# Reductions across partitions by turns on TensorE, and a last stage without GpSimd

## What was changed

- The three all-reduces across partitions become: turn the per-partition values into rows on TensorE, reduce on VectorE, spread the result along a row, and turn it back into a column in PSUM.
- The high part of the projection weights is written by three ScalarE passes that scale as they read; the low part by three VectorE passes in place of one GpSimd pass. Their load is issued earlier. Two waits of TensorE for w_out move to where it is used.
- The first iteration's first turn of q and k comes later in VectorE's order, and so do the statistics of tile 1.
- PT holds 2 x 48 instead of 2 x 64 columns per pair, and ScalarE copies only those.
- The last stage: the clip is done in place on XNT with bounds of plus and minus gamma x CLIP / QB; ScalarE scales to the high part; VectorE scales and subtracts for the low part; the 12 matmuls of a tile fill 768 columns over two PSUM banks, in four sets of banks by turns; one addition per tile. GpSimd has no part in it.

The core of the diff:

```diff
-        PT = [sb(f"PT{i}", [P, 4, P]) for i in range(2)]
+        PT = [sb(f"PT{i}", [P, 4, 2 * S]) for i in range(2)]
...
+        pairs = [ctx.enter_context(nc.psum_tensor(n, [P, 2, 512], F32)) for n in ("psS", "psO", "psPC", "psA")]
+        psS = [pairs[0][:, i, :].rearrange("p (a b) -> p a b", b=SP2) for i in range(2)]
+        psO = [pairs[1][:, i, :] for i in range(2)]
+        psP = pairs[2][:, 0, :].rearrange("p (a b) -> p a b", b=P)
+        psC = pairs[2][:, 1, :]
+        psA = [pairs[3][:, i, :] for i in range(2)]
...
+        SUMS = {"weights": (11, 3), "mean": (0, 1), "gamma": (5, 1)}
+        ORDER = list(SUMS)
+        turned = psC[:, 0:P]
+        whole = psC[:, P:2 * P]
+
+        def pe_rows(pe, which):
+
+            at, n = SUMS[which]
+            if k := ORDER.index(which):
+                pe.wait_ge(row_all, k)
+            nc.tensor.transpose(turned[0:n, :], small[:, at:at + n], ident[:]).then_inc(row_mm, 1)
+
+        def pe_columns(pe, which):
+
+            n = SUMS[which][1]
+            pe.wait_ge(row_all, ORDER.index(which) + 1)
+            nc.tensor.transpose(whole[:, 0:n], spread[0:n, :], ident[0:n, 0:n]).then_inc(col_mm, 1)
+
+        def dve_across(dve, which, op):
+
+            n = SUMS[which][1]
+            k = ORDER.index(which)
+            dve.wait_ge(row_mm, k + 1)
+            nc.vector.tensor_reduce(small[0:n, 20:21], turned[0:n, :], AX.X, op).then_inc(row_red, 1)
+            dve.wait_ge(row_red, k + 1)
+            if k > 0:
+                dve.wait_ge(col_mm, k)
+            if op == ALU.max:
+                a = nc.vector.tensor_scalar(spread[0:n, :], turned[0:n, :], small[0:n, 20:21], None, ALU.max)
+            else:
+                a = nc.vector.tensor_scalar(spread[0:n, :], turned[0:n, :], 0.0, small[0:n, 20:21], ALU.mult, ALU.add)
+            a.then_inc(row_all, 1)
...
+                if (s, t) == (-1, 1):
+                    pe.wait_ge(wq_max, 2)
+                    pe_rows(pe, "weights")
+                    pe_columns(pe, "weights")
+                if (s, t) == (0, 4):
+                    pe.wait_ge(s_abs, 1)
+                    pe_rows(pe, "mean")
+                if (s, t) == (0, 6):
+                    pe_columns(pe, "mean")
...
-                    nc.scalar.activation(PT[un % 2][:], psP[:], ACT.Copy).then_inc(p_ev, 1)
+                    nc.scalar.activation(PT[un % 2][:].rearrange("p k (v s) -> p k v s", v=2),
+                                         psP.rearrange("p k (v s) -> p k v s", v=2)[:, :, :, 0:S], ACT.Copy).then_inc(p_ev, 1)
...
+                    dve_across(dve, "mean", ALU.add)
+                if (s, t) == (0, 7):
+                    dve.wait_ge(col_mm, 2)
+                    nc.vector.tensor_scalar(small[:, 2:3], whole[:, 0:1], 1.0 / (E * E), None, ALU.mult).then_inc(s_prep, 1)
...
-                if nxt and t == 4:
+                if nxt and cur and t == 4:
                     dve_turn(dve, n, p, 0)
                 if nxt and t == 4:
                     dve_project(dve, n, p, 2, 0)
                 if prev and t == 4:
                     dve_residual(dve, s - 1, 1)
-                if emb and t == 4:
+                if emb and t == (4 if cur else 5):
...
-        xs = [xp[i][:].rearrange("p k m -> p (k m)")[:, 0:KT * R * P] for i in range(2)]
-        xq = [O[:].rearrange("p s g -> p (s g)")[:, i * KT * R * P:(i + 1) * KT * R * P] for i in range(2)]
         xhl = [z[:].rearrange("p r e -> p (r e)").bitcast(F16).rearrange("p (w n) -> p w n", w=2) for z in (z1, z2)]
         wt = qp[0][:].rearrange("p j c -> p (j c)").bitcast(F16)[:, 0:KT * E].rearrange("p (k n) -> p k n", k=KT)
-        ybanks = [psS[0], psS[1], psP, psA[0], psA[1], psC]
-        ybank = [b[:].rearrange("p a b -> p (a b)") if len(b[:].shape) == 3 else b[:] for b in ybanks]
-
-        def quantised(eng, one):
-
-            for s in range(ST):
-                one(s, s % 2)
-
-        def first(s, n):
-
-            return s < n
+        ysets = [p[:].rearrange("p a b -> p (a b)")[:, 0:R * E] for p in pairs]
...
-                def mean():
-
-                    pool.wait_ge(s_abs, 1)
-                    nc.gpsimd.partition_all_reduce(small[:, 1:2], small[:, 0:1], P,
-                                                   bass.bass_isa.ReduceOp.add).then_inc(s_pool0, 1)
...
-                pool.wait_ge(wq_max, 4)
-                nc.gpsimd.partition_all_reduce(small[:, 17:20], small[:, 11:14], P,
-                                               bass.bass_isa.ReduceOp.max).then_inc(wq_all, 1)
-                pool.wait_ge(wq_all, 1)
...
-                pool.wait_ge(wq_hi, 1)
-                flat16 = wq16[:].rearrange("p w k n -> p w (k n)")
-                nc.gpsimd.tensor_tensor(flat16[:, 1, :], wq_in, flat16[:, 0, :], ALU.subtract).then_inc(wq_lo, 1)
-                iterations(pool, pool_iteration, mean)
-                pool.wait_ge(g_max, 1)
-                nc.gpsimd.partition_all_reduce(small[:, 6:7], small[:, 5:6], P, bass.bass_isa.ReduceOp.max).then_inc(g_all, 1)
-                pool.wait_ge(g_all, 1)
-
-                def pool_low2(s, b):
-
-                    pool.wait_ge(x_hi, s + 1)
-                    nc.gpsimd.tensor_tensor(xhl[b][:, 1, :], xq[b], xhl[b][:, 0, :], ALU.subtract).then_inc(x_lo, 1)
-
-                quantised(pool, pool_low2)
...
-                act.wait_ge(wq_sc, 7)
-                nc.scalar.activation(wq16[:].rearrange("p w k n -> p w (k n)")[:, 0, :], wq_in, ACT.Copy).then_inc(wq_hi, 1)
+                act.wait_ge(wq_sc, 3)
+                for g in range(3):
+                    nc.scalar.activation(wq16_parts[:, 0, :, g, :], wq_parts[:, :, g, :], ACT.Identity, bias=small[:, 9:10],
+                                         scale=wq_scale[:, g:g + 1]).then_inc(wq_hi, 1)
                 act.wait_ge(w_ffn_in, 16 * 3)
                 iterations(act, act_iteration)
                 act.wait_ge(g_sc, 3)
 
-                def act_scale(s, b):
-
-                    if not first(s, 2):
-                        act.wait_ge(x_cl, s - 1)
-                    nc.scalar.activation(xs[b].unsqueeze(1), XNT[:, s:s + 1, :], ACT.Identity, bias=small[:, 9:10],
-                                         scale=small[:, 10:11]).then_inc(x_sc, 1)
-
-                def act_high2(s, b):
-
-                    if not (s == ST - 1):
-                        act_scale(s + 1, 1 - b)
+                for s in range(ST):
                     act.wait_ge(x_cl, s + 1)
-
-                    if not first(s, 2):
-                        act.wait_ge(y_mm, s * 3 - 3)
-                    nc.scalar.activation(xhl[b][:, 0, :], xq[b], ACT.Copy).then_inc(x_hi, 1)
-
-                act_scale(0, 0)
-                quantised(act, act_high2)
+                    if s >= 2:
+                        act.wait_ge(y_mm, s - 1)
+                    nc.scalar.activation(xhl[s % 2][:, 0, :].unsqueeze(1), XNT[:, s:s + 1, :], ACT.Identity,
+                                         bias=small[:, 9:10], scale=small[:, 10:11]).then_inc(x_hi, 1)
...
+                dve_across(dve, "weights", ALU.max)
+                dve.wait_ge(col_mm, 1)
...
+                    dve.wait_ge(wq_hi, g + 1)
+                    nc.vector.scalar_tensor_tensor(wq16_parts[:, 1, :, g, :], wq_parts[:, :, g, :], scale[:, g:g + 1],
+                                                   wq16_parts[:, 0, :, g, :], ALU.mult, ALU.subtract).then_inc(wq_lo, 1)
...
-                dve.wait_ge(g_all, 1)
-                nc.vector.reciprocal(small[:, 7:8], small[:, 6:7]).then_inc(g_sc, 1)
-                nc.vector.tensor_scalar(small[:, 8:9], small[:, 6:7], small[:, 2:3], 1.0 / QB, ALU.mult,
+                dve_across(dve, "gamma", ALU.max)
+                dve.wait_ge(col_mm, 3)
+                nc.vector.reciprocal(small[:, 7:8], whole[:, 0:1]).then_inc(g_sc, 1)
+                nc.vector.tensor_scalar(small[:, 8:9], whole[:, 0:1], small[:, 2:3], 1.0 / QB, ALU.mult,
                                         ALU.mult).then_inc(g_sc, 1)
                 dve.wait_ge(g_sc, 2)
                 nc.vector.tensor_scalar(small[:, 10:11], small[:, 7:8], QB, None, ALU.mult).then_inc(g_sc, 1)
-
-                def dve_clip(s, b):
-                    dve.wait_ge(x_sc, s + 1)
-
-                    if not first(s, 2):
-                        dve.wait_ge(x_lo, s - 1)
-                    nc.vector.tensor_scalar(xq[b], xs[b], CLIP, -CLIP, ALU.min, ALU.max).then_inc(x_cl, 1)
-
-                def dve_add(s, b):
+                nc.vector.tensor_scalar(small[:, 6:7], whole[:, 0:1], CLIP / QB, None, ALU.mult).then_inc(g_sc, 1)
+                nc.vector.tensor_scalar(small[:, 43:44], whole[:, 0:1], -CLIP / QB, None, ALU.mult).then_inc(g_sc, 1)
+                dve.wait_ge(g_sc, 5)
+
+                def dve_clip(s):
+                    x = XNT[:, s:s + 1, :]
+                    nc.vector.tensor_scalar(x, x, small[:, 6:7], small[:, 43:44], ALU.min, ALU.max).then_inc(x_cl, 1)
+
+                def dve_low2(s):
```

(95 more changed lines are left out.)

11 lines of the change are left out of this document (4 added, 7 removed).

## What the kernel has to compute

```python
def _L0_attn_ref(inputs, W_qkv, b_qkv, W_out, b_out):
    x = inputs @ W_qkv + b_qkv
    x = x.reshape(Bv, HEADS, Sv, -1)
    q, k, v = jnp.split(x, 3, axis=-1)
    qk = jnp.einsum('bhse,bhte->bhst', q, k) * scale
    attn = jax.nn.softmax(qk + mask, axis=-1)
    sa = jnp.einsum('bhst,bhte->bhse', attn, v).reshape(Bv, Sv, -1)
    return sa @ W_out + b_out

def _L0_ffn_ref(x, weight, ln_gamma, ln_beta):
    xn = (x - mu) * jax.lax.rsqrt(var + LN_EPS) * ln_gamma + ln_beta
    beta = jnp.mean(jnp.abs(weight))
    w_q = jnp.clip(ste_round(weight / (beta + EPS)), -1.0, 1.0)
    gamma = jnp.max(jnp.abs(xn))
    xq = jnp.clip(xn * QB / gamma, -QB + EPS, QB - EPS)
    y = jnp.einsum('bsd,du->bsu', xq, w_q)
    return y * (gamma * beta / QB)

h = jnp.concatenate([_L0_tok_ref(x, W, b, pos_emb), txt], axis=1)
h = h + _L0_attn_ref(_layernorm(h), ...)
h = h + _L0_ffn_ref(_layernorm(h), weight, ln_gamma, ln_beta)
```

## The kernel as it stood

| what | value |
|---|---|
| median of 3 runs | 709.69 us (707.75 to 712.31) |
| profiled execution, its own time | 704.63 us |
| profiled execution, span of the core | 702.8 us |
| TensorE matmul busy | 575.6 us, 82% |
| VectorE busy | 535.9 us, 76% |
| ScalarE busy | 348.9 us, 50% |
| GpSimd busy | 307.6 us, 44% |
| gamma's last partial maximum until the end of the span | 644.9 to 702.8 us |

### Profiler output for the unedited kernel

The page is one execution under the profiler, slowest core; times in us unless marked ns, Lnnn a source line. Parts: engine busy times, 40 slices in busy tenths (PEclk is TensorE's granted clock), DMA queues, the critical chain, the costliest instruction groups (busy, mean ns, idle before and its releaser), DMA issues.

```text
span 702.8 us, 23927 instructions
## 1 busy us (share of the span) xinstructions
PE 575.6 (82%) x10400; PEld 424.6 (60%) x10400; DVE 535.9 (76%) x999; ACT 348.9 (50%) x675; POOL 307.6 (44%) x333
## 2 busy tenths in 40 slices
PE   4374989998989898989898989898999899853554
PEld 3242666676767676767676767676776667642333
DVE  4563678788888888888888888888878877534697
ACT  0131645455555555555555555556564736332562
POOL 0332535354535353636363636363636353200554
PEclk9576999999999999999999999999999896765699
DMA  7101010101010101010101010100000000000133
GB/s 231 55 29 46 2 49 3 47 2 48 3 48 2 48 3 48 2 48 2 49 3 47 3 47 3 47 2 25 3 10 2 3 3 3 2 1 0 78 126 157
DMA packets 11848, 23.29 MB, mean 33 GB/s; under 512 B 2144, under 2 KB 5856, under 8 KB 11744
## 3 DMA queue, kind: packets, MB, share of 16 engines
q1 hardware_dynamic: 11744, 21.77, 9.2%
HBM read 13.37 MB, written 6.29 MB: 28 GB/s over the span
## 4 chain that ended last, share of the span: by engine, by line
DVE 37%; PE 35%; issue 13%; POOL 8%; ACT 4%; DMA 1%; SPq 1%; POOLq 0%; DVEq 0%; ACTq 0%
PE psA L329 6%; PE psO L264 6%; PE psA L304 6%; DVE Sm L537 5%; PE psS L235 5%; DVE qT L649 4%; PE psP L248 4%; DVE z L602 4%; DVE O L560 4%; DVE qkv L639 3%; DVE kT L649 3%; POOL kp L510 3%; DVE mx L541 3%; DVE st L654 2%; PE psC L365 2%
## 5 line engine op out<-in xcount | busy, mean ns | idle before, releaser
L485 POOL TENSOR_TENSOR Pr<-Sm,mx 128x384 f32<-128x384 f32 x128 | 109.7, 858 | 256.9 <-DVE mx L541 249.1
L401 ACT ACTIVATE PT<-psP 128x512 f32<-128x512 f32 x128 | 78.0, 609 | 179.4 <-PE psP L248 179.0
L537 DVE SCALAR_TENSOR_TENSOR Sm<-psS,small,mask 128x384 f32<-128x384 f32 x128 | 76.3, 596 | 80.9 <-PE psS L235 80.9
L329 PE MATMUL psA<-wq,hT 128*128 128x384 f16 x576 | 113.6, 337 | 17.9 <-DVE qkv L639 15.6
L264 PE MATMUL psO<-PT,vT 48*17 48x48 f32 x4096 | 115.9, 209 | 1.9 <-ACT PT L401 1.8
L264 PEld LDWEIGHTS psO<-PT,vT 48*17 48x17 f32 x4096 | 96.4, 97 | 33.0 <-issue 27.1
L248 PE MATMUL psP<-ident,Pr 128*128 128x128 f32 x512 | 87.5, 296 | 8.2 <-ACT Pr L406 8.2
L235 PEld LDWEIGHTS psS<-kT,qT 32*48 32x48 f16 x4096 | 65.8, 98 | 42.0 <-issue 39.6
L235 PE MATMUL psS<-kT,qT 32*48 32x48 f16 x4096 | 82.4, 182 | 1.4 <-DVE kT L649 1.4
L329 PEld LDWEIGHTS psA<-wq,hT 128*128 128x128 f16 x576 | 50.2, 100 | 53.7 <-DVE qkv L639 17.7
L406 ACT ACTIVATE Pr<-Pr 128x384 f32<-128x384 f32 x128 | 66.8, 522 | 15.8 <-POOL Pr L485 15.8
(11 more groups left out here) (97 smaller groups left out, 803.8 us busy)
## 6 DMA issues: line engine op xcount, KB each, us to landing
xp<-x_patches SPq DMA_DIRECT2D x16, 384.0 KB, 3.5
out<-H SPq DMA_DIRECT2D x16, 384.0 KB, 2.3
H<-txt_whole SPq DMA_DIRECT2D x16, 240.0 KB
H<-emb SPq DMA_DIRECT2D x32, 40.0 KB
tw_sb<-tok_w SPq DMA_DIRECT2D x1, 768.0 KB, 5.1
O<-w_qkv SPq DMA_DIRECT2D x1, 768.0 KB, 6.2
H<-emb SPq DMA_DIRECT2D x16, 48.0 KB
bq_sb<-b_qkv SPq DMA_DIRECT2D x1, 384.0 KB, 7.2
```

What stands on the lines that cost most here:

```text
L329: mm = nc.tensor.matmul(A_bank(par, 3 + 2 * r + ch)[:, 0:384], hT16[:, hw, k, r * P:(r + 1) * P], wq16[:, ww, k, ch * 384:(ch + 1) * 384], ...
L401: nc.scalar.activation(PT[un % 2][:], psP[:], ACT.Copy).then_inc(p_ev, 1)
L485: nc.gpsimd.tensor_tensor(Pr[t % 2][:, :, 0:S], Sm[t % 2][:], mx[t % 2][:].unsqueeze(2).to_broadcast([P, SLOTS, S]), ALU.subtract).then_in ...
L537: nc.vector.scalar_tensor_tensor(Sm[t % 2][:], psS[t % 2][:, :, 0:S], unscale, mask[:].unsqueeze(1).to_broadcast([P, SLOTS, S]), ALU.mult, ...
```

## A guess before measuring

Custom GpSimd work and what its next instruction waits for were taken to bound the first passes and last stage, TensorE the middle. Savings of 4.5 + 6 + 8 + 1 = 19.5 us took 709.7 to 690 us, range 683 to 699.

## Timing with the edit

New time over old: 0.9625, so faster.

The changed kernel takes 682.36 us (median of 4 runs, 681.61 to 685.38) against 709.0 us of the kernel before (4 runs, 707.75 to 712.31): a ratio of 0.9625, with a 95% interval of 0.9581 to 0.967. The recorded execution of the changed kernel took 682.22 us, its span is 680.4 us. All ratios leave out runs more than 1.5% above the fastest of their kernel beside them, while medians and ranges use every run.

The account below looks back on a forecast made before the run.

Parts of the forecast that it names:

- the reduction of the weights: First passes: without GpSimd's reduction stall and subtraction, the first normalised tile is done near 26 us, not 30.6; 4.5 us saved.
- that of the mean: First iteration: GpSimd idles 6.93 us after its all-reduce while scores wait; turns and three short VectorE steps replace it; 6 us saved.
- the last stage: End of the kernel, paced by VectorE: cheaper tiles and no GpSimd start of the stage; 8 us saved.
- the narrower copy of PT: The narrower copy of PT and the moved turn together give perhaps 1 us.
- The three places: Where gains were expected: weights 4.5 us, mean 6 us, last stage 8 us.
- The pace: Last stage, VectorE per tile: clip 0.56, low-part pass about 0.96, addition about 1.02; 2.54 us against some 3.0.
- the start of the stage: GpSimd's start of the last stage would be gone; included in the 8 us, with no separate size given.
- its strongest rival: Last stage: clip stays 1.57 us, low-part pass takes 1.5, a tile 4.3; kernel 720 us; slower had chance 0.03.
- Gamma: Reduction of gamma: costs about what it did before, so no saving was counted.

## Looking back

### Why the prediction was wrong

The forecast was 690 us, 683 to 699, and faster with a chance of 0.92. The kernel became faster, and at 682.36 us lies just below the range. The saving was forecast as 19.5 us: 4.5 for the reduction of the weights, 6 for that of the mean, 8 for the last stage, 1 for the narrower copy of PT (the transposed probabilities) and a turn of q and k that was moved to later. It was 26.6 us. The three places were right, but two terms were too small, and their order was not right: the mean gave the most, and not the last stage.

**Main cause.** GpSimd's all-reduces take 0.4 us each, but GpSimd returns to ordinary instructions only 6.6 to 7.7 us after one. Where the next work stands behind that return, the other engines run out of work: in the first iteration of the kernel before, nothing ran from 55.0 to 61.2 us, behind the all-reduce of the mean. From the first scores' mask addition to the first transpose of the attention output O, the stretch in which this pause lies, the changed kernel takes 11.1 us less. With the mean's all-reduce alone put back, that stretch grew by 9.1 us and the kernel took 695.11 us, 12.75 us more. The last stage, 10.9 us shorter in the traces, is the second part, and the weights, 4.6 us, the third.

**The mean: forecast 6 us, measured 11.1 us in the traces, 9.1 us of it when put back alone.** This is the step that failed most. It took the 6.93 us of idle time behind the all-reduce, less about 1 us for what replaced it, as the cost. The wait must be counted from the moment when the input was there: the score maxima were ready at 52.57 us and GpSimd took them up at 61.26 us, 8.7 us later. Of these, 1.35 us lay ahead of the all-reduce, as the end of 6.03 us in which GpSimd shows no work, 0.40 us in it, and 6.93 us behind it. The changed kernel starts 0.08 us after its maxima, so the wait is 8.6 us of the 11.1. The other 2.5 us follow the wait, and the forecast had no term for them. TensorE, after 8.2 us without matmuls, ran at half of its 2.4 GHz until about 70 us. With the mean put back, it did so until about 63 us, and keeping it busy with spare turns during the stall brought the clock back to its upper level and 1.5 us of the time; for the longer stretch of the kernel before, an estimate from the same marks is 2.7 us. In the kernel before one more low-clock stretch followed in that iteration (0.79 of full speed from 82 to 90 us in both recorded executions), which the changed kernel hasn't got there; what brings it on was not tested. It cost about 0.7 us, and the turns and VectorE passes that replaced the all-reduce take some 0.8 us back, both read from the traces and not tried alone.

**The weights: forecast 4.5 us, measured 4.6 us.** The end of the first normalisation moved from 30.6 to 26.0 us. The split was shown too. With only the weights' reduction back on GpSimd it ended at 27.9 us and the kernel took 685.16 us, so about 1.9 us were the stall and 2.7 us GpSimd's subtraction, beside which three VectorE passes took 3.73 us and not 1.06. Not all of the 2.8 us that this kernel took longer is that stall: in its trace 2.3 us arose at a lower granted clock before the first scores.

**The last stage: forecast 8 us, measured 10.9 us.** The pace was nearly right: a tile was forecast at 2.54 us and takes 2.44, against 3.01 before. The forecast's 0.46 us a tile make 7.4 us over 16 tiles, which left some 0.6 us for the start of the stage. That start is the part that was mis-sized: from the joined maximum to the first matmul it took 10.49 us and takes 5.28, 5.2 us less. The input of GpSimd's first subtraction there had stood ready at 649.9 us, and it began at 653.46, again 6.8 us after an all-reduce; that is 3.6 of the 5.2 us. This was read from the traces; the old start was not put back alone. From the first matmul to the end the gain was 5.7 us and not 7.4, although the pace was a little better than forecast: in the kernel before the third to sixth clips started 3.2, 2.6 and 2.3 us apart, against 3.01 us later, and in the changed one the first 12 matmuls take 2.72 us and not 1.48, with 3.92 us between the starts of the third and the fourth clip.

**Why the clip became short.** The forecast held that it goes from 1574 ns to 0.56 us where GpSimd is quiet, and its strongest rival that it stays at 1.57 us. It takes 0.67 us by the trace, 0.59 from its start to the next pass. With an unused GpSimd subtraction put beside the stage and nothing else changed, the clip took 1.48 us, a tile 3.27 us, and the kernel 695.21 us. So a GpSimd pass running beside it was the cost, and not the form or the buffers of the clip. In the kernel before a clip took 1.91 us in the steady course. Both slow clips end 0.4 us after GpSimd's pass does, whenever they began: it looks as if the clip is held up until GpSimd has finished. The Trainium skill, "VectorE: DVE Perf Modes", section "Mode 2×_2P — use both read ports for one tensor", says that a one-input pass on 32-bit data in SBUF gets twice the rate by using both read ports; the trace has 0.67 us for it against 1.01 us for a two-input pass of the same 768 elements, faster but not half. The Trainium skill, "GPSIMD Engine Reference", section "8. Key points", says that GpSimd contends with such passes; the traces agree, with 0.67 us alone against 1.48 us beside GpSimd.

**Gamma: forecast about as before.** That held: 2.29 us from maximum to first clip with the turns, 2.45 us with gamma's all-reduce alone put back, where GpSimd had no other work before or after it.

**PT and the moved turn: forecast 1 us.** The stretch with the moved turn, from the first normalisation to the first mask addition, became 0.6 us shorter. That it was the turn isn't shown: in the recorded executions of four variants that were edited elsewhere, this stretch took 1.7 to 2.3 us longer with the same code, in three of them at a granted clock of 0.66 against 0.78. The copy of PT fell from 609 to 502 ns and gave nothing in an iteration at full clock, 35.26 us in both kernels: ScalarE isn't what such an iteration waits for.

**What the two spans hide.** They differ by 22.4 us, the medians by 26.6. The execution recorded of the kernel before was a short one, with 2 iterations of 36.8 us. A second recorded execution of the same unedited kernel had 7 and a span of 709.5 us, 29.1 us above the changed kernel's, which had 6. The four stretches that became shorter sum to 4.6 + 0.6 + 11.1 + 10.9 = 27.2 us; the middle was 4.8 us longer in the recorded executions, with 6 long iterations against 2. The kernel before spreads too: its later medians beside the variants were 707.27 us (7 runs) and 707.61 us (13 runs), and 703.27 us (10 runs) when it was run ten times more as a kernel of its own. Against these the changed kernel, which was run beside the first 709.0 us only, gains 25, 25 and 21 us. So part of the last microseconds beyond the forecast may be the spread of the kernel before, and the two undersized terms are the rest.

The Trainium skill, "GPSIMD Engine Reference", section "2.1 Instruction dispatch", states that the first call to a freshly loaded kernel of GpSimd pays about 6 us for loading its code, with no instruction to be seen. The traces agree on the way in (6.03 us idle ahead of the mean's all-reduce in the kernel before, 5.76 us with it put back). The runs show only the gaps, and not that code is loaded in them. On the way out they show as much again, 6.64 to 7.72 us before the next ordinary instruction; its reason is open.

### What to carry to other kernels

Count a rare GpSimd operation by what waits from the time its input is ready until GpSimd is back at ordinary work, here 8.7 us for a reduction of 0.4 us. In this kernel it was harmless only where GpSimd had nothing else to do before and after. When VectorE's one-input passes look slow, look for a GpSimd pass in the same microseconds before changing their form. And compare two recorded executions of one kernel stretch by stretch before reading a small difference of another one from a single trace.

### What was not expected of the hardware

- The same program's iterations last 35.26 or 36.8 us. The long ones contain some 3 us at a granted clock of about half (0.54 of full speed from 178 to 181 us in the changed kernel), behind a pause of the matmuls that the short ones have too (1.25 us from 175 to 178 us, against 1.26 us from 139.7 to 142.7 us, the same place one iteration before, where the clock stayed up). Two recorded executions of one kernel had 2 and 7 of them. Five more at 1.5 us are 7.5 us, and the spans differ by 6.7 us. The times of that kernel range from 697.97 to 713.31 us, which is more than this pair explains. What decides whether the clock falls is open.
- The changed kernel's four runs lie within 3.8 us, and each variant's four within 2.7 to 4.1 us. The kernel before's first four lie within 4.6 us, and its later 7, 13 and 10 within 11 to 12.4 us. Whether it truly varies more wasn't tested with equal numbers of runs.
- All of GpSimd's returns from an all-reduce to an ordinary instruction took about the same: 6.64, 6.78, 6.93, 7.04, 7.25 and 7.72 us.
